# Local attention in a fused decoder: probabilities turned on VectorE, mixes in four row tiles, score banks for all four quads

## The edit

- Probabilities: four buffers instead of two for `prob`, `negmax`, `den` and `rden`; the scores of the four quads stand in four banks (the two of before and the two halves of `p_turn`).
- The turn of the probabilities goes from TensorE (and ScalarE's copy) to one `nc.vector.transpose` a quad, which turns each 32x32 block where it stands.
- The mixes: the array is split into four tiles of 32 rows. A tile takes the 32 keys of one window (previous or own) for one half of the tokens, with all 16 heads as 512 columns, and each tile writes a bank of its own. A pass has two halves of eight mixes instead of four parts of four.
- `xw` keeps 4 turned blocks of 128 tokens for a sequence instead of 10; one copy by ScalarE instead of three.
- The weight products of the next layer are made near the end of each pass (one part in each), none in the scores stretch.
- `laid_k` shares the memory of `xw` in one tile `cross_q`.

```diff
-        self.xw = sb("xw", [P, 2, T // WINDOW + 2, P])
+        self.cross_q = sb("cross_q", [P, 4 * NT])
+        self.xw = self.cross_q[:, 0:8 * P].rearrange("p (s b n) -> p s b n", s=SEQS, b=4)
+        self.laid_k = self.cross_q[:, 8 * P:8 * P + 4 * T].rearrange("p (m a n) -> p m a n", m=2, a=2)
...
-        prob_t = sb("prob_t", [P, QUADS, PAIRS_OF_WINDOWS, P])
+        prob = sb("prob", [P, QUADS, WINDOWS * KEYS])
+        prob_t = sb("prob_t", [P, QUADS, 2, 4, 2, WINDOW])
...
+        p_quad = [*p_score, p_turn[:, 0, :], p_turn[:, 1, :]]
+        def mix_from(w):
+            return p_quad[w % 4].rearrange("p (a h n) -> p h a n", h=2, n=WINDOW)
 
         def mix_to(w):
-            odd, at = w % 2, WINDOW * (w - w % 2)
-            return y_t[:, 8 * odd:8 * odd + 8, at:at + 2 * WINDOW].rearrange("p h (w n) -> p h w n", w=2)
+            return y_t[:, :, WINDOW * w:WINDOW * (w + 1)].rearrange("p (h a) n -> p h a n", h=2)
+        def windows_bank(n):
+            return p_turn[:, 0, :] if n < SEQS else p_norm
...  ScalarE
-            def copy_turned(it, u):
-                act.wait_ge(turned, QUADS * it + u + 1)
...
-                nc.scalar.copy(prob_t[:, u].rearrange("p w n -> p (w n)"), p_turn[:, u % 2, :]).then_inc(turned_out, 1)
+            def copy_windows(n):
+                act.wait_ge(xw_sum, n + 1)
+                nc.scalar.copy(xw[:, n % 2].rearrange("p w n -> p (w n)"), windows_bank(n)).then_inc(xw_set, 1)
...  VectorE
+            def turn_probs(it, u):
+                dve.wait_ge(probs_set, QUADS * it + u + 1)
+                if u == 0 and it:
+                    dve.wait_ge(mixed, WINDOWS * it)
+                nc.vector.transpose(prob_t[:, u].rearrange("p f a b n -> p (f a b n)"), prob[:, u, :]).then_inc(turned, 1)
...
                     denominators(it, 1)
+                    turn_probs(it, 0)
                 if feeds:
                     dve.wait_ge(root_inv, b + 1)
                     nc.vector.tensor_tensor(out=xn, in0=xc, in1=rstd, op=ALU.mult).then_inc(ln_set, 1)
                 if attends:
                     highest(it, 3)
                     denominators(it, 2)
+                    turn_probs(it, 1)
                     denominators(it, 3)
+                    turn_probs(it, 2)
...  (three products of the gate)
+                if attends:
+                    turn_probs(it, 3)
...  TensorE
+            def turn_windows(n):
+                pe.wait_ge(shifted_in, n + 1)
+                if n >= SEQS:
+                    pe.wait_ge(logged, QUADS * n)
+                    pe.wait_ge(b1_set, layer_of(n) + 1)
+                for half in range(2):
+                    for own in range(2):
+                        first, to = FRONT + P * half - WINDOW * (1 - own), P * (2 * half + own)
+                        last = nc.tensor.transpose(windows_bank(n)[:, to:to + P], xs[:, n % SEQS, first:first + P], ident[:])
                 last.then_inc(xw_sum, 1)
...
-            def turn_probs(it, u):
...
-                for i in range(PAIRS_OF_WINDOWS):
-                    last = nc.tensor.transpose(p_turn[:, u % 2, i * P:(i + 1) * P], prob[:, u % 2, i * P:(i + 1) * P],
-                                               ident[:])
...
+            def mix(it, half):
+                if half == 0:
+                    pe.wait_ge(exped, QUADS * (it + 1))
+                    pe.wait_ge(turned, QUADS * (it + 1))
+                    pe.wait_ge(xw_set, it + 2 if it == 0 else it + 1)
+                for own in range(2):
+                    for c in range(4):
+                        rows = slice(32 * c, 32 * c + 32)
+                        if half and not own:
+                            pe.wait_ge(mixed_v if c % 2 else mixed_a, PAIRS_OF_WINDOWS * it + c // 2 + 1)
+                        last = nc.tensor.matmul(p_quad[c].rearrange("p (j a n) -> p j a n", j=QUADS, a=4),
+                                                xw[rows, it % 2, 2 * half + own, :], prob_t[rows, :, half, :, own, :],
+                                                start=not own, stop=True, skip_group_check=True)
+                        if own:
                             last.then_inc(mixed, 1)
...  order of TensorE in a pass
                 if attends:
+                    scores(it, 2)
                     shift(it, 1)
-                    scores(it, 2)
+                    scores(it, 3)
...
-                    turn_probs(it, 0)
                     shift(it, 2)
-                    scores(it, 3)
...
                 if attends:
                     mix(it, 0)
                 if makes:
-                    turn_windows(n, 0)
-                    turn_windows(n, 1)
+                    turn_windows(n)
                     project(n, 0)
                     project(n, 1)
-                if attends:
-                    mix(it, 1)
-                if makes:
                     sum_squares(n, 0)
                     project(n, 2)
                     sum_squares(n, 1)
+                if attends:
+                    mix(it, 1)
...
-                if prepares(it):
-                    pe.wait_ge(xw_set, 3 * n + 2)
-                    multiply_next_weights(layer_of(it + SEQS), 0)
...
                 if attends:
                     attend(it, 1)
+                if makes_weights(it):
+                    multiply_next_weights(layer_of(it) + 1, it % SEQS)
```

More of the change, by code:

```diff
@@ L1157, in transformer_layers @@
         rn = sb("rn", [P, 2, 2, T])
-        laid_k = sb("laid_k", [P, 2, 2, T])
+        laid_k = tiles.laid_k
         laid_q = sb("laid_q", [P, 2, 2, T])
         k_pairs, q_pairs = tiles.k_pairs, tiles.q_pairs
[L1162 to L1165, removed]
-        prob_t = sb("prob_t", [P, QUADS, PAIRS_OF_WINDOWS, P])
+        negmax = sb("negmax", [P, QUADS, WINDOWS], F32R)
+        den = sb("den", [P, QUADS, WINDOWS])
+        rden = sb("rden", [P, QUADS, WINDOWS])
+        prob = sb("prob", [P, QUADS, WINDOWS * KEYS])
+        prob_t = sb("prob_t", [P, QUADS, 2, 4, 2, WINDOW])
         y_t = tiles.y_t
@@ L1230, in prepares, with makes_weights @@
             return it % SEQS == 0 and layer_of(it) + 1 < DEPTH
+        def makes_weights(it):
+            return layer_of(it) + 1 < DEPTH
         def prepares_ffn(it):
@@ L1434, in exponentials @@
                 act.wait_ge(shifted, k + 1)
-                if k >= 2:
-                    act.wait_ge(turned, k - 1)
-                nc.scalar.activation(prob[:, u % 2, :], p_score[u % 2][:, :], ACT.Exp, scale=QK_SCALE).then_inc(exped, 1)
-            def copy_turned(it, u):
-                act.wait_ge(turned, QUADS * it + u + 1)
-                if u == 0 and it:
-                    act.wait_ge(mixed, WINDOWS * it)
-                nc.scalar.copy(prob_t[:, u].rearrange("p w n -> p (w n)"), p_turn[:, u % 2, :]).then_inc(turned_out, 1)
+                if it:
+                    act.wait_ge(turned, k - 3)
+                nc.scalar.activation(prob[:, u, :], p_quad[u], ACT.Exp, scale=QK_SCALE).then_inc(exped, 1)
             def copy_mix(it, w):
@@ L1514, in _ @@
             square(1, 3)
-            copy_turned(0, 2)
-            copy_turned(0, 3)
-            copy_windows(1, 0)
+            copy_windows(1)
             copy_mix(0, 0)
+            copy_mix(0, 2)
             square(1, 4)
@@ L1735, in _ @@
             denominators(0, 1)
+            turn_probs(0, 0)
             highest(0, 3)
             scale(1, 1)
+            turn_probs(0, 1)
             denominators(0, 2)
@@ L1740, in _ @@
             lay(1, 0)
+            turn_probs(0, 2)
             scale(1, 2)
+            turn_probs(0, 3)
             scale(1, 3)
@@ L1811, in _ @@
                     copy_mix(it, 1)
+                    copy_mix(it, 3)
                 if makes:
@@ L1821, in _ @@
                     copy_mix(it, 5)
+                    copy_mix(it, 7)
                 if makes:
@@ L1888, in sum_squares @@
                     pe.wait_ge(logged, QUADS * n + j)
-                if m == 0 and n:
-                    pe.wait_ge(b1_set, layer_of(n) + 1)
+                if m == 0 and n >= SEQS:
+                    pe.wait_ge(xw_set, n + 1)
                 nc.tensor.matmul(p_norm[:, t * T:(t + 1) * T], head_ones[:], sqs[:, m % 2, :], start=True, stop=True)\
                     .then_inc(summed, 1)
[L1895 to L1905, removed]
+            def turn_windows(n):
[7 more added lines that the diff above has]
+                        last = nc.tensor.transpose(windows_bank(n)[:, to:to + P], xs[:, n % SEQS, first:first + P], ident[:])
                 last.then_inc(xw_sum, 1)
@@ L1919, in scores @@
                 pe.wait_ge(paired[j], PAIRING * (it + 1))
[L1920 to L1924, removed]
+                if it:
+                    pe.wait_ge(mixed_v if j % 2 else mixed_a, PAIRS_OF_WINDOWS * it)
+                    if j >= 2:
+                        pe.wait_ge(vo_set, 4 * layer_of(min(it - 1 + SEQS, ITEMS - 1)) + 2 * ((it - 1) % SEQS) + 2)
+                elif j == 2:
```

(26 more changed lines are left out.)

147 lines of the change are left out of this document (36 added, 111 removed).

## What the kernel has to compute

```python
def local_attention(q, k, v):
    ...
    sim = jnp.einsum('bhwie,bhwje->bhwij', bq, bk2) * QK_SCALE      # 32 queries x 64 keys
    sim = jnp.where(mask, -jnp.finfo(sim.dtype).max, sim)
    attn = jax.nn.softmax(sim, -1)
    out = jnp.einsum('bhwij,bhwje->bhwie', attn, bv2)
    return out.reshape(b, h, n, d)

def attn_layer(x, Wqkv, qs, ksc, Wo):
    ...
    q = l2norm(q) * qs
    k = l2norm(k) * ksc
    q = q * cos * scale + rotate_half(q) * sin * scale
    k = k * cos * inv + rotate_half(k) * sin * inv
    out = local_attention(q, k, v)
    ...
    return out @ Wo
```

## Where the time went without the edit

| | |
|---|---|
| time, median of 3 | 613.65 us (613.23 to 614.87) |
| profiled execution, span of the slowest core | 607.5 us |
| spans of the eight cores | 605.1 to 607.5 us |
| TensorE (PE) busy | 575.0 us, 95% |
| VectorE (DVE) busy | 446.4 us, 73% |
| ScalarE (ACT) busy | 372.7 us, 61% |
| GpSimd (POOL) busy | 330.7 us, 54% |
| granted TensorE clock, mean of the cores | 0.991 to 0.996 |

### One profiled run, no edit

One profiled execution on the slowest core, in us unless ns is written; L12 is line 12 of the kernel. 1 busy time (PEld: TensorE's weight loads), 2 busy tenths in 40 slices (PEclk: granted clock), 3 DMA queues, 4 the chain that ended last, 5 costly groups with the idle time before them and its releaser, 6 DMA issues. The chain is left out here.

```text
span 607.5 us, 14676 instructions; the slowest of 8 cores (605.1 to 607.5 us)
## 1 busy us (share of the span) xinstructions
PE 575.0 (95%) x5490; PEld 456.3 (75%) x5490; DVE 446.4 (73%) x904; ACT 372.7 (61%) x735; POOL 330.7 (54%) x314
## 2 busy tenths in 40 slices
PE   9999998987899999999999999999998999999986
PEld 7666675775678887878878778787786878868775
DVE  5767755778886886868868688686886877868733
ACT  4677756655654747667476674766746668466442
POOL 2730000047693963969639696396962969728400
PEclk9999999998899999999999999999999999999999
DMA  8300000026122045220452204522045230412300
GB/s 186 134 1 1 2 2 1 1 80 188 57 80 56 11 128 182 70 72 10 129 182 70 71 9 122 189 71 71 6 117 198 54 88 1 113 29 52 89 1 17
DMA packets 33061, 44.65 MB, mean 73 GB/s; under 512 B 5344, under 2 KB 31968, under 8 KB 32224
## 3 DMA queue, kind: packets, MB, share of 16 engines
q1 hardware_dynamic: 19168, 31.13, 18.8%
q10 hardware_dynamic: 13824, 12.59, 6.3%
HBM read 18.27 MB, written 0.26 MB: 31 GB/s over the span
## 5 line engine op out<-in xcount | busy, mean ns | idle before, releaser
L290 POOL TENSOR_TENSOR t_w_attn<-t_w_attn 128x256 f32<-128x256 f32 x96 | 79.0, 827 | 128.2 <-ACT t_w_attn L279 121.8
L295 POOL TENSOR_TENSOR t_attn_in<-t_v_attn 128x512 f32<-128x512 f32 x96 | 130.4, 1368 | 21.4 <-DVE f_laid_k L1636 12.0
L1299 POOL TENSOR_TENSOR f_prob<-f_prob,f_rden 128x512 f32<-128x512 f32 x48 | 52.5, 1095 | 77.0 <-DVE f_rden L1658 77.0
L1994 PE MATMUL t_ps<-t_y_t,t_w_vo 128*128 128x256 f32 x384 | 90.4, 380 | 0.8 <-ACT t_y_t L1452 0.8
L285 DVE TENSOR_TENSOR t_v_attn<-t_ps,t_straight 128x512 f32<-128x512 f32 x96 | 65.7, 685 | 29.6 <-ACT t_w_attn L279 16.2
L1994 PEld LDWEIGHTS t_ps<-t_y_t,t_w_vo 128*128 128x128 f32 x384 | 72.7, 190 | 11.2 <-ACT t_y_t L1452 1.4
L279 ACT ACTIVATE t_w_attn<-t_ps 128x512 f32<-128x512 f32 x96 | 57.0, 595 | 36.0 <-PE t_ps L274 33.0
L272 PE MATMUL t_ps<-t_xs_hi,t_wqk_hi 128*128 128x256 f32 x192 | 64.3, 335 | 2.5 <-issue 1.9
L286 DVE TENSOR_TENSOR t_v_attn<-t_ps,t_crossed 128x512 f32<-128x512 f32 x96 | 65.2, 679 | 0.0
L1892 PE MATMUL t_ps<-t_w_attn,t_head_ones 128*128 128x256 f32 x192 | 57.7, 391 | 0.0
L578 ACT ACTIVATE a_prob<-t_ps,a_negmax 128x128 f32<-128x128 f32 (+1 forms) x128 | 47.0, 427 | 16.0 <-DVE a_negmax L751 9.1
(11 more groups left out here) (194 smaller groups left out, 1237.1 us busy)
## 6 DMA issues: line engine op xcount, KB each, us to landing
t_raw<-w_layers SPq DMA_DIRECT2D x6, 2632.0 KB, 12.3
t_k_pairs<-f_laid_k SPq DMA_DIRECT2D x192, 64.0 KB, 2.1
t_q_pairs<-f_laid_q ACTq DMA_DIRECT2D x96, 128.0 KB, 2.3
t_w_attn<-w_attn SPq DMA_DIRECT2D x1, 576.0 KB, 5.2
t_trig<-consts SPq DMA_DIRECT2D x1, 512.0 KB, 7.1
t_attn_in<-x SPq DMA_DIRECT2D x2, 128.0 KB, 3.4
out<-stream SPq DMA_DIRECT2D x1, 256.0 KB, 2.4
t_w_attn<-w_attn SPq DMA_DIRECT2D x1, 196.0 KB, 4.5
```

The lines of the kernel that those rows point to most:

```text
L290: nc.gpsimd.tensor_tensor(out=t.sqs[:, m % 2], in0=t.sq[:, m % 2, 0], in1=t.sq[:, m % 2, 1], op=ALU.add)\
L295: nc.gpsimd.tensor_tensor(out=t.rot[:, k % 3], in0=t.up[:, k % 2], in1=t.vp[:, k % 2, ::-1, :], op=ALU.add)\
L1994: last = nc.tensor.matmul(p_att, w_vo[:, layer_of(it) % 2, head, :], y_t[:, head, :], start=(head == 0), stop=(head == HEADS - 1))
```

## Forecast, written ahead of the run

TensorE was taken as the bound, busy 419.6 of 432 us. Of 40.8 us leaving it (30.1 turns, 10.7 window turns), half was taken as real, with VectorE's turns as second limit: 20 us, from 613.65 to 593 us, range 577 to 615.

## Timing with the edit

Change in run time: +5.0%.

The kernel became slower: 645.37 us (642.7 to 652.39) against 614.13 us (613.23 to 614.87), a ratio of 1.0502 with an interval of 1.0456 to 1.0548.

A forecast was written before the change was run, and what follows sets the result against it.

The forecast's parts named there:

- What TensorE saves: In the six layers, TensorE loses 30.1 us of probability turns and 10.7 us of window turns: 40.8 us, 3.4 a pass.
- The mixes in four row tiles: In the mixes, four tiles run together at twice the columns, so their 53.9 us stay about the same; nothing counted.
- The rival in the prediction: Four 32-row tiles run two at a time, mixes' 53.9 us double, time ends near 627 us; slower given 0.15.
- VectorE's turns: Scores and feed-forward stretch: four turns of 0.68 us, 2.7 us a pass, 33 us in all, only partly filling idle time.
- TensorE sets the pace: In the six layers TensorE is the limit, busy 419.6 of 432 us; half of 40.8 us removed becomes saved time.
- The weight products: Next layer's weight products on TensorE only move within the passes; no time was counted for them.

## Review

### Why the prediction was wrong

It forecast 593 us (577 to 615), from 613.65 us; the change gave 645.37 us, 5.0% slower.

**The main cause.** The change took work off TensorE and with it the cover of waits. In ten middle passes TensorE was busy 19.6 us less (371.2 to 351.6 us) and idle 45.2 us more (9.2 to 54.4 us). The programs of the engines are fixed orders, and before the change the turns and the four small groups of mixes stood just where TensorE would else have waited for ScalarE, GpSimd, VectorE and the transfers. Of the 25.6 us that ten passes took longer, 20.0 us lie in the projection stretch, from the first mix to the next mean matmul; some 5 of these are weight products that moved there from the other stretch, so about 15 us are new waits there and about 11 us stand in the scores stretch, from the mean matmul to the first mix (an estimate). Two parts of the loss were shown by changing TensorE's order alone or with the order of the copies. With the fourth quad's scores alone moved behind the variance matmul the kernel took 631.6 us (ratio to the kernel before 1.0363 instead of 1.0502). With, besides, the second half of the mixes moved into TensorE's 0.9 us wait for GpSimd, and its copies into idle time of ScalarE and VectorE, the ratio was 1.0232. With these two repairs 2.7 of the 5.0% are back. Part of the loss, 5.5 of 33.2 us of span, is that the cores drifted apart (605.1 to 607.5 us before, 628.2 to 640.7 us after): the waits for key transfers differ from core to core, 9.8 us on the fastest and 15.1 us on the slowest.

**What TensorE saves.** The prediction added the busy times of the removed groups, 30.1 us of turns and 10.7 us of window turns, to 40.8 us. In this trace the records of matmuls overlap at their ends, and groups that overlap are each counted in full: TensorE's busy time fell only from 575.0 to 554.5 us, 20.5 us, although the mixes gave 3.4 us as well. This term was twice too large. Nearer to a group's price is the distance from its start to the start of the next: four turns of 0.60 us stood 0.35 us ahead of the shift behind them, before the change.

```profile
308.54 0.60 PE L1961 MATMUL t_ps<-t_ident,f_prob 128*128 128x128 f32 x4
308.89 0.46 PE L1946 MATMUL t_ps<-f_negmax,t_ident_r 128*128 128x512 f32 x1
```

**The mixes in four row tiles.** The prediction counted them as unchanged, and that was right: 50.5 us after 53.9 us. Sixteen records of 512 columns take 2.00 us, 0.5 us for each four, and one 512-column pass alone, a shift, is 0.48 us long. So four tiles do run together. The rival in the prediction, by which they ran two at a time and the time ended near 627 us, had the sign right for a wrong reason. The Trainium skill, TensorEngine Tiling (Array Packing), "Theoretical Speedup", puts the gain for a small dimension of up to 32 at up to four times; sixteen times 0.48 us over the 2.00 us measured is 3.8 times, which agrees.

**VectorE's turns.** The four turns a pass were priced at 0.68 us each, and that was right (676 ns). The Trainium skill, Vector Engine (DVE) Microarchitecture Reference, section 3.8, says that the 32x32 transpose keeps up one element per cycle and lane; that a turn is as long as the reduction of the same 512 columns, 680 ns, agrees. That the turns would eat into the gain was not borne out: with only 32 of 512 columns turned, 24 us of VectorE's work less, the kernel took 640.6 us, ratio 1.0517 (1.0485 to 1.0549) against 1.0502. They stand beside waits, 2.58 us behind the first of them, and the last ends before TensorE is free for the mixes (329.46 and 329.60 us).

**TensorE sets the pace.** This is the step that failed and turned the sign. It holds for the kernel before (371.2 of 380.4 us busy in ten passes) and was carried over to the kernel after, where it fails (351.6 of 406.0 us). The prediction took half of the saved work as saved time, 20 us, gave no reason for the half, put the cost of the new order at nothing, and looked at TensorE's matmuls only as a list of work. The order put the scores of the fourth quad ahead of the variance matmul. Their keys arrived 4.4 us behind the mean matmul: TensorE stood 1.86 us in the pass shown, and the variance, root, hidden products, gate and mixes stood behind it. A warning was to be read in the trace before the change: there the last key transfer landed 2.4 to 2.8 us behind the mean matmul and the fourth scores started 4.5 us behind it, while the new order asked for them after 2.5 us. With the fourth scores back in their old place the stretch from the mean matmul to the first mix was 12.60 us instead of 13.57 us, below the 13.07 us of the kernel before. The other part is the cover in the projections: two groups of mixes in place of four left TensorE 0.94 us bare ahead of the first square sums and 0.93 us ahead of a projection in the same pass, where before the change it waited for nothing.

**The weight products.** The prediction said that they only move, and no large price was found for it. In the kernel with both repairs, made twice in every second pass, they lengthened the projection stretch by 0.9 us there and the time not at all (ratio 1.0214 against 1.0232), since most of it went into TensorE's wait for the keys (6.2 us on the mean of the cores, 2.8 us with the doubling). Put behind the last square sums of a pass, they left the span at 621.5 us (621.8 us). No run put them back into the scores stretch.

**What stays open.** With both repairs the kernel is still 2.3% slower than before (interval 1.9 to 2.75%), and what sets its pace is not shown. About 6.5 us of that arise ahead of the first feed-forward's mean matmul (194.44 against 187.99 us). There TensorE waits 3.1 us for GpSimd in one place, and in the changed kernel sixteen mixes right behind that wait took 3.80 us instead of 2.00 us: the granted clock was 0.50 from 166 to 172 us, the lower of its two levels of 1.2 and 2.4 GHz. Between 150 us and the mean matmul it was 0.87 in the changed kernel, 0.85 in the repaired one and 0.95 before the change. No run tried another order there. In the other passes 0.6 to 0.8 us remain on the slowest core (0.4 to 0.6 us on the mean of the cores), and moving or doubling the weight products does not take them away. VectorE's wait for GpSimd's rotations, 8.5 us in the changed kernel, is 17.9 us in the repaired one, so the loop of scale, rotation and lay over two buffers of scales is a suspect; but its wait ahead of the same scales for ScalarE's squares fell from 23.9 to 11.7 us. A run with a third buffer was not made, and it is not shown.

### What to carry to other kernels

When the busiest engine is near 98% busy, its small pieces of work can also be the cover for other engines' latencies: here removing 20 us of them brought 45 us of bare waits. Before such a change, go through the new order of the in-order engine and ask for each instruction when its last input arrives in the old trace, above all for one that is moved ahead of another chain's matmul. Compare the spans of all cores too: one stretch was equal on all eight, and the one with the bare waits for transfers was not. Price removed work by the distance between starts and not by the group's busy time, and test whether the old bound still holds by making some work twice.

### What the runs showed of the hardware

Four row tiles of 32 with 512 columns of f32 ran side by side, each into its own bank: 16 records in 2.00 us, where one 512-column record alone is 0.48 us long.

VectorE's turn of 128x512 f32 in 32x32 blocks took 676 ns and that of 128x32 took 173 ns.

The sixteen mixes took 3.80 us in a stretch with a granted clock of 0.50 (166 to 172 us), right behind a 3.1 us wait of TensorE, and 2.00 us at 1.00.

VectorE's laying of queries (f32 128x512 with both inputs and the output in SBUF) became longer though its work stayed the same: 34.2 us and a mean of 714 ns before, 40.3 us and 840 ns after, single ones 1.35 us. These stood beside GpSimd's rotations; whether that is the reason was not tested.
